# Where the matmul operands lie in SBUF: all of them first, each buffer on a multiple of 2048 bytes

## The chip, the core and the metric

The kernel runs on one core of a Trainium2 chip. The metric is the device time of one execution in microseconds (us), taken as the median of three runs; the time is that of the one core. Beside it stands one execution that was taken by the hardware profiler, from which all rows below come.

## What is computed

A gated graph unit is applied three times to each of 16 batches of 512 nodes with 256 features, and the result is added to the input and normalised. The reference, cut to that:

```python
h = x                                            # 16 x 512 x 256
for _ in range(3):
    a_in  = jnp.einsum('nm,bmd->bnd', in_mat, h)     # in_mat = out_mat = adj, 512 x 512
    a_out = jnp.einsum('nm,bmd->bnd', out_mat, h)
    av = jnp.concatenate([a_in, a_out], axis=-1)
    z  = jax.nn.sigmoid(_lin(av, w3_w, w3_b) + _lin(h, u3_w, u3_b))
    r  = jax.nn.sigmoid(_lin(av, w4_w, w4_b) + _lin(h, u3_w, u3_b))
    hv = jnp.tanh(_lin(av, w5_w, w5_b) + _lin(r * h, u5_w, u5_b))
    h  = (1.0 - z) * h + z * hv
return _layernorm(x + h, axis=-1)
```

Because `in_mat` and `out_mat` are the same matrix, the two halves of w3, w4 and w5 are added once, and each acts as one 256 x 256 matrix on `a = adj h`.

## The kernel before

**Units.** Batches are worked on in pairs, slot 0 and slot 1, and the three steps of the two slots alternate: step 0 of slot 0, step 0 of slot 1, step 1 of slot 0, and so on. One step of one slot is a unit, numbered k = 0 to 5 in a pair; units with even k work on slot 0, those with odd k on slot 1. There are 8 pairs and 48 units. The first and the last pair are written out with small differences; the rest is a loop on every engine.

**Numbers in two parts.** TensorE multiplies in float32r. Each operand is kept as a high part, rounded by ScalarE, and a low part, the rest, taken by VectorE; `product` (L426 to L430) makes three matmuls of one product: high by high, low by high, high by low. The stationary operand of a matmul (128 x 128) comes first in the code, the moving one (128 x 512) second. In the profile's rows the moving operand's name stands first: `bank<-hT_hi,u3T_hi` moves `hT_hi` past the weights `u3T_hi`, and is one matmul of line 428, 429 or 430.

**A unit on TensorE** has 84 matmuls of 128 x 512, in the order of lines 500 to 524, always two halves j of the output features:

- u3 (12 matmuls): moving the state `hT_hi[s]`, `hT_lo[s]`, weights `u3T`
- w4 (12) and w3 (12): moving `aT_hi`, `aT_lo`, weights `w4T`, `w3T`
- w5 (12): moving `aT`, weights `w5T`
- u5 (12): moving `rh_hi`, `rh_lo`, weights `u5T`, into the banks that w5 has begun
- the adjacency of the next unit (24): moving `adjT_hi`, `adjT_lo`, weights (stationary) `nat_hi[s]`, `nat_lo[s]` of the other slot

The order of the instructions of every engine is written out by hand, with a semaphore for each hand-over. ScalarE copies banks out, rounds and takes the sigmoids and tanh; VectorE takes the low parts (`aT_lo` L676, `rh_lo` L870, `hT_lo` L671, `nat_lo` L879), adds, gates and block-transposes; small DMAs on SyncE's queue carry the transposed blocks from `h_blocks` to `nat`.

**Buffers.** `sb(name, shape)` takes SBUF in the order of the calls, so that a buffer begins where the one before it ended, with each size rounded up to 32 bytes. `to_row` is a filler that brings the first matmul operand, `adjT_hi`, to byte 18432 of each partition, which is 9 times 2048. A weight buffer has 2048 bytes in each partition, `nat`, `hT`, `aT` and `rh` 4096 each, `adjT` 8192. In the kernel before, small buffers lie between the operands:

```python
        ident = sb("ident", [P, P])                          # 512 bytes
        nat_hi.append(sb("nat_hi1", [P, NT * D], F32R))
...
        small = sb("small", [P, 32])                         # 128 bytes
...
        moment_space = sb("moment_space", [P, 32])           # 128 bytes
...
        stats = [sb(f"stats{s}", [P, NT, 6]) for s in range(SLOTS)]   # 2 x 96 bytes
        hT_hi.append(sb("hT_hi1", [P, DT, N], F32R))
```

By these sizes the buffers begin at these remainders. Names with 0 and 1 are the slots'.

| buffers | role on TensorE | start mod 2048 before | mod 256 before | start mod 2048 with the change |
|---|---|---|---|---|
| adjT, aT, hT0 (hi and lo) | moving | 0 | 0 | 0 |
| u3T, w4T, u5T, nat0 | weights | 0 | 0 | 0 |
| nat1 | weights | 512 | 0 | 0 |
| rh | moving | 512 | 0 | 0 |
| w5T | weights | 640 | 128 | 0 |
| w3T | weights | 768 | 0 | 0 |
| hT1 | moving | 960 | 192 | 0 |
| x_in, x_mixed, x_res, x_blocks, h_blocks, nat, hT (float32), y, u_sb, r_sb, z_sb, v_sb, rh, change | of the other engines and DMAs | 960 | 192 | 1056 |
| adj_in | transposed at the start | 1184 | 160 | 1280 |

Of the kernel before, what the change touches and what calls it, by code (L numbers as in the profile page):

```python
# [52 lines left out]
def gated_graph_steps_kernel(nc: bass.Bass, x, adj, w3_w, w3_b, u3_w, u3_b, w4_w, w4_b,  # L53
                             w5_w, w5_b, u5_w, u5_b, out):
    F32 = mybir.dt.float32
    F32R = mybir.dt.float32r
# [3 lines left out]
    P = 128  # L60
    B, N, D = x.shape
    STEPS = 3
    SLOTS = 2
    PAIRS = B // SLOTS
    UNITS = STEPS * SLOTS
    NT = N // P
    DT = D // P
# [33 lines left out]
    with ctx:  # L101
        def sb(name, shape, dt=F32):
            return ctx.enter_context(nc.sbuf_tensor(name, shape, dt))
# [5 lines left out]
        WEIGHTS = ("u3", "w4", "w3", "w5", "u5")  # L109
        BIASES = ("w3", "w4", "w5", "u3", "u5")  # L110
# [3 lines left out]
        def pair_of(name, shape, dt):  # L114
            return [sb(f"{name}{s}", shape, dt) for s in range(SLOTS)]
# [1 line left out]
        sb("to_row", [P, (-RESERVED % ROW) // 4])  # L117
        adjT_hi = sb("adjT_hi", [P, NT, N], F32R)
        adjT_lo = sb("adjT_lo", [P, NT, N], F32R)
        wT_hi, wT_lo = {}, {}  # L120
        for w in ("u3", "w4", "u5"):
            wT_hi[w] = sb(f"{w}T_hi", [P, DT, D], F32R)
            wT_lo[w] = sb(f"{w}T_lo", [P, DT, D], F32R)
        nat_hi = [sb("nat_hi0", [P, NT * D], F32R)]
        nat_lo = [sb("nat_lo0", [P, NT * D], F32R)]
        hT_hi = [sb("hT_hi0", [P, DT, N], F32R)]
        hT_lo = [sb("hT_lo0", [P, DT, N], F32R)]
        aT_hi = sb("aT_hi", [P, DT, N], F32R)
        aT_lo = sb("aT_lo", [P, DT, N], F32R)

        ident = sb("ident", [P, P])
        nat_hi.append(sb("nat_hi1", [P, NT * D], F32R))
        nat_lo.append(sb("nat_lo1", [P, NT * D], F32R))
        rh_hi = sb("rh_hi", [P, DT, N], F32R)
        rh_lo = sb("rh_lo", [P, DT, N], F32R)

        small = sb("small", [P, 32])
        bias_in = small[:, 0:10].rearrange("p (b t) -> p b t", t=DT)
        bias = small[:, 10:16].rearrange("p (g t) -> p g t", t=DT)
        minus_half = small[:, 16:20]  # L140
        minus_mean = small[:, 20:24]
        wT_hi["w5"] = sb("w5T_hi", [P, DT, D], F32R)
        wT_lo["w5"] = sb("w5T_lo", [P, DT, D], F32R)

        moment_space = sb("moment_space", [P, 32])
        moments = [moment_space[:, 8 * s:8 * s + 8].rearrange("p (t m) -> p t m", m=2) for s in range(SLOTS)]
        var_eps = [moment_space[:, 16 + 4 * s:20 + 4 * s] for s in range(SLOTS)]
        rstd = [moment_space[:, 24 + 4 * s:28 + 4 * s] for s in range(SLOTS)]
        wT_hi["w3"] = sb("w3T_hi", [P, DT, D], F32R)
        wT_lo["w3"] = sb("w3T_lo", [P, DT, D], F32R)  # L150

        stats = [sb(f"stats{s}", [P, NT, 6]) for s in range(SLOTS)]
        hT_hi.append(sb("hT_hi1", [P, DT, N], F32R))
        hT_lo.append(sb("hT_lo1", [P, DT, N], F32R))

        x_in = pair_of("x_in", [P, NT, D], F32)
        x_mixed = pair_of("x_mixed", [P, NT, D], F32)
# [771 lines left out]
```

## Time and profile before

| | |
|---|---|
| median of 3 runs | 951.02 us (950.61 to 951.09) |
| the profiled execution | 950.59 us, of which its span is 948.8 us |
| TensorE busy (matmul) | 932.7 us, 98% of the span |
| VectorE busy | 814.4 us, 86% |
| ScalarE busy | 471.6 us, 50% |
| granted TensorE clock, mean of the span | 0.994 of full speed (2.4 GHz) |

The span runs from the first to the last instruction; 1.8 us of the execution lie around it. Matmuls overlap one another, so that the mean duration of one in a row (0.39 us) is longer than the distance from the start of one to the start of the next; a stage's pace is read from the starts. Times in rows are us from the start of the span unless marked ns.

### The profile page before, as it was taken

The page shows a single profiled execution, that of the slowest core. Times are in us where ns is not written, and L with a number is a line of the kernel's source. Part 1 is how long each engine was busy: PE and PEld are TensorE (multiplying, and loading weights), DVE is VectorE, ACT ScalarE, POOL GpSimd, SP SyncE. Part 2 cuts the span into 40 slices and gives each one's busy share as a digit, 9 for nine tenths or more (in the row PEclk, how much of TensorE's full clock was granted, in tenths as well). Part 3 has the DMA queues.
Part 4 walks back from the last instruction along what each step waited for, and adds up shares of the span by engine and source line. Part 5 has one row for each costly group of instructions (what it writes and reads, how often), then busy time and mean ns, then how long its engine had stood idle before and what let it go on. Part 6 is the DMA issues. An engine that isn't in the chain of part 4 may idle for free.

```text
span 948.8 us, 11675 instructions
## 1 busy us (share of the span) xinstructions
PE 932.7 (98%) x4098; PEld 765.8 (81%) x4098; DVE 814.4 (86%) x1366; ACT 471.6 (50%) x794; POOL 31.0 (3%) x37
## 2 busy tenths in 40 slices
PE   8999999999999999999999999999999999999994
PEld 7888888888888888888888888888888888888883
DVE  6878799888998889978898888988889888898877
ACT  5544555455544554455445554555445544554443
POOL 1000000000000000000000000000000000000005
PEclk9999999999999999999999999999999999999997
DMA  6321232223222322233223412243113321231111
GB/s 201 88 67 45 56 78 88 67 68 81 50 88 66 98 57 44 88 86 91 44 44 98 120 47 44 46 129 91 44 44 82 117 66 44 64 92 45 45 35 55
DMA packets 67360, 68.90 MB, mean 73 GB/s; under 512 B 5264, under 2 KB 62608, under 8 KB 67344
## 3 DMA queue, kind: packets, MB, share of 16 engines
q1 hardware_dynamic: 67184, 68.70, 26.8%
q8 instruction: 8, 0.13, 0.0%
q14 instruction: 8, 0.07, 0.0%
q0 software_dynamic: 160, 0.01, 0.0%
HBM read 19.40 MB, written 8.39 MB: 29 GB/s over the span
## 4 chain that ended last, share of the span: by engine, by line
PE 97%; POOL 1%; DMA 1%; issue 1%; DVE 1%; ACT 0%; POOLq 0%; SPq 0%; DVEq 0%
PE bank L428 32%; PE bank L430 32%; PE bank L429 32%; DMA adj_in<-in_adj_dram 1%; PE bank L464 0%; POOL hT L419 0%; POOL x_mixed L416 0%; DVE rh_lo L870 0%; POOL moment_space L404 0%; DVE y L842 0%; POOLq L101 0%; DVE bank L862 0%; ACT r_sb L610 0%; ACT z_sb L622 0%; DVE rh L866 0%
## 5 line engine op out<-in xcount | busy, mean ns | idle before, releaser
L562 ACT CAST aT_hi<-bank 128x512 fp32r<-128x512 f32 x96 | 56.6, 589 | 198.8 <-PE bank L430 198.8
L428 PE MATMUL bank<-adjT_hi,nat_hi 128*128 128x512 f32 x384 | 149.5, 389 | 0.0
L430 PE MATMUL bank<-adjT_hi,nat_lo 128*128 128x512 f32 x384 | 149.4, 389 | 0.0
L429 PE MATMUL bank<-adjT_lo,nat_hi 128*128 128x512 f32 x384 | 149.4, 389 | 0.0
L862 DVE TENSOR_TENSOR bank<-bank,u_sb 128x512 f32<-128x512 f32 x96 | 66.7, 699 | 84.6 <-PE bank L430 82.4
L590 ACT ACTIVATE v_sb<-bank,small 128x512 f32<-128x512 f32 x96 | 66.3, 690 | 85.4 <-PE bank L430 85.4
L743 DVE STREAM_TRANSPOSE h_blocks<-hT 128x512 f32<-128x512 f32 x94 | 101.9, 1084 | 0.0
L610 ACT ACTIVATE r_sb<-bank,small 128x512 f32<-128x512 f32 x96 | 65.7, 689 | 56.6 <-DVE bank L862 56.6
L597 ACT COPY u_sb<-bank 128x512 f32<-128x512 f32 x96 | 56.3, 587 | 73.8 <-PE bank L430 73.8
L428 PEld LDWEIGHTS bank<-adjT_hi,nat_hi 128*128 128x128 f32 x384 | 72.1, 188 | 15.0
L430 PEld LDWEIGHTS bank<-adjT_hi,nat_lo 128*128 128x128 f32 x384 | 72.1, 188 | 15.0
L429 PEld LDWEIGHTS bank<-adjT_lo,nat_hi 128*128 128x128 f32 x384 | 72.1, 188 | 14.9
L622 ACT ACTIVATE z_sb<-bank,small 128x512 f32<-128x512 f32 x96 | 61.9, 689 | 33.3 <-DVE bank L874 33.3
L726 DVE TENSOR_TENSOR change<-v_sb,hT 128x512 f32<-128x512 f32 x94 | 64.4, 685 | 13.9 <-ACT v_sb L590 13.9
L428 PE MATMUL bank<-aT_hi,w5T_hi 128*128 128x512 f32 x192 | 76.1, 396 | 0.0
L429 PE MATMUL bank<-aT_lo,w5T_hi 128*128 128x512 f32 x192 | 75.9, 395 | 0.0
L428 PE MATMUL bank<-rh_hi,u5T_hi 128*128 128x512 f32 x192 | 75.7, 394 | 0.0
L430 PE MATMUL bank<-aT_hi,w5T_lo 128*128 128x512 f32 x192 | 75.7, 394 | 0.0
L428 PE MATMUL bank<-hT_hi,u3T_hi 128*128 128x512 f32 x192 | 75.3, 392 | 0.0
L430 PE MATMUL bank<-hT_hi,u3T_lo 128*128 128x512 f32 x192 | 75.2, 392 | 0.0
L429 PE MATMUL bank<-hT_lo,u3T_hi 128*128 128x512 f32 x192 | 75.2, 392 | 0.0
L430 PE MATMUL bank<-rh_hi,u5T_lo 128*128 128x512 f32 x192 | 75.2, 391 | 0.0
(99 smaller groups left out, 1928.5 us busy)
## 6 DMA issues: line engine op xcount, KB each, us to landing
nat<-h_blocks SPq DMA_DIRECT2D x188, 128.0 KB, 2.6
x_in<-in_x_dram SPq DMA_DIRECT2D x16, 512.0 KB, 4.1
x_res<-x_in SPq DMA_DIRECT2D x16, 512.0 KB, 3.8
x_mixed<-in_x_dram SPq DMA_DIRECT2D x15, 512.0 KB, 3.7
hT<-x_blocks SPq DMA_DIRECT2D x60, 128.0 KB, 2.7
out_dram<-y SPq DMA_DIRECT2D x15, 512.0 KB, 4.9
adj_in<-in_adj_dram SPq DMA_DIRECT2D x2, 512.0 KB, 5.2
change<-in_L_gnn_u_w_dram SPq DMA_DIRECT2D x2, 256.0 KB, 7.8
```

The source lines that it names most:

```text
L428: nc.tensor.matmul(bank[:, :], w_hi, m_hi, start=first, stop=False)
L429: nc.tensor.matmul(bank[:, :], w_hi, m_lo, start=False, stop=False)
L430: return nc.tensor.matmul(bank[:, :], w_lo, m_hi, start=False, stop=last)
L562: nc.scalar.copy(aT_hi[:, j, :], ra_bank[j][:, :]).then_inc(a_hi_ready, 1)
L590: nc.scalar.activation(v_sb[:, j, :], v_bank[j][:, :], ACT.Tanh, bias=bias[:, 2, j:j + 1]).then_inc(v_ready, 1)
L597: nc.scalar.copy(u_sb[:, j, :], u_bank[j][:, :]).then_inc(u_copied, 1)
L610: nc.scalar.activation(r_sb[:, j, :], ra_bank[j][:, :], ACT.Sigmoid, bias=bias[:, 1, j:j + 1]).then_inc(r_ready, 1)
L622: nc.scalar.activation(z_sb[:, j, :], z_bank[j][:, :], ACT.Sigmoid, bias=bias[:, 0, j:j + 1]).then_inc(z_ready, 1)
L726: nc.vector.tensor_tensor(change[:, j, :], v_sb[:, j, :], hT[s][:, j, :], ALU.subtract).then_inc(diff_ready, 1)
L743: nc.vector.transpose(h_blocks[s][:, :].rearrange("p (b t d i) -> p d b t i", b=QUADS, t=NT, d=DT)[:, j], hT[s][:, j, :].rearrange("p (t j ...
L862: nc.vector.tensor_tensor(ra_bank[j][:, :], ra_bank[j][:, :], u_sb[:, j, :], ALU.add).then_inc(r_summed, 1)
```

## The change

The calls of `sb` are put in another order. All buffers whose names end in `_hi` or `_lo` come first, one behind the other, and the small buffers follow them; the two spaces that held several small tables, `small` and `moment_space`, become separate buffers. Since each operand buffer's size is a multiple of 2048, each begins at a multiple of 2048. Nothing else is changed: every engine has the same instructions in the same order with the same waits, and only the addresses in them differ. The float32 buffers behind the small ones begin 96 bytes later than before.

```diff
         adjT_hi = sb("adjT_hi", [P, NT, N], F32R)
         adjT_lo = sb("adjT_lo", [P, NT, N], F32R)
-        wT_hi, wT_lo = {}, {}
-        for w in ("u3", "w4", "u5"):
-            wT_hi[w] = sb(f"{w}T_hi", [P, DT, D], F32R)
-            wT_lo[w] = sb(f"{w}T_lo", [P, DT, D], F32R)
-        nat_hi = [sb("nat_hi0", [P, NT * D], F32R)]
-        nat_lo = [sb("nat_lo0", [P, NT * D], F32R)]
-        hT_hi = [sb("hT_hi0", [P, DT, N], F32R)]
-        hT_lo = [sb("hT_lo0", [P, DT, N], F32R)]
+        wT_hi = {w: sb(f"{w}T_hi", [P, DT, D], F32R) for w in WEIGHTS}
+        wT_lo = {w: sb(f"{w}T_lo", [P, DT, D], F32R) for w in WEIGHTS}
+        nat_hi = pair_of("nat_hi", [P, NT * D], F32R)
+        nat_lo = pair_of("nat_lo", [P, NT * D], F32R)
+        hT_hi = pair_of("hT_hi", [P, DT, N], F32R)
+        hT_lo = pair_of("hT_lo", [P, DT, N], F32R)
         aT_hi = sb("aT_hi", [P, DT, N], F32R)
         aT_lo = sb("aT_lo", [P, DT, N], F32R)
-
-        ident = sb("ident", [P, P])
-        nat_hi.append(sb("nat_hi1", [P, NT * D], F32R))
-        nat_lo.append(sb("nat_lo1", [P, NT * D], F32R))
         rh_hi = sb("rh_hi", [P, DT, N], F32R)
         rh_lo = sb("rh_lo", [P, DT, N], F32R)
 
-        small = sb("small", [P, 32])
...
-        wT_hi["w5"] = sb("w5T_hi", [P, DT, D], F32R)
-        wT_lo["w5"] = sb("w5T_lo", [P, DT, D], F32R)
-
-        moment_space = sb("moment_space", [P, 32])
...
-        wT_hi["w3"] = sb("w3T_hi", [P, DT, D], F32R)
-        wT_lo["w3"] = sb("w3T_lo", [P, DT, D], F32R)
-
-        stats = [sb(f"stats{s}", [P, NT, 6]) for s in range(SLOTS)]
-        hT_hi.append(sb("hT_hi1", [P, DT, N], F32R))
-        hT_lo.append(sb("hT_lo1", [P, DT, N], F32R))
+        ident = sb("ident", [P, P])
+        bias_in = sb("bias_in", [P, len(BIASES), DT])
+        bias = sb("bias", [P, 3, DT])
+        minus_half = sb("minus_half", [P, NT])
+        minus_mean = sb("minus_mean", [P, NT])
+        moments = pair_of("moments", [P, NT, 2], F32)
+        var_eps = pair_of("var_eps", [P, NT], F32)
+        rstd = pair_of("rstd", [P, NT], F32)
+        stats = pair_of("stats", [P, NT, 6], F32)
 
         x_in = pair_of("x_in", [P, NT, D], F32)
```

## Rows read from the trace of the kernel before

**Rows 1.** The page: span, TensorE, granted clock in 40 slices, chain that ended last.

```profile
span 948.8 us, 11675 instructions
...
PE 932.7 (98%) x4098; PEld 765.8 (81%) x4098; DVE 814.4 (86%) x1366; ACT 471.6 (50%) x794; POOL 31.0 (3%) x37
...
PEclk9999999999999999999999999999999999999997
...
PE 97%; POOL 1%; DMA 1%; issue 1%; DVE 1%; ACT 0%; POOLq 0%; SPq 0%; DVEq 0%
```

**Rows 2.** What TensorE waited for in the whole span: total us, times, longest.

```profile
PE bank L530 <- DVE hT L783: 5.3, 2, 3.8
PE bank L470 <- POOL ident L383: 2.0, 1, 2.0
PE bank L464 <- DMA adj_in<-in_adj_dram: 0.9, 1, 0.9
PE bank L477 <- DMA x_in<-in_x_dram: 0.3, 1, 0.3
```

**Rows 3.** Windows, adjacency with nat1 then nat0: length, each engine's busy time, clock.

```profile
core 0: us, PE busy (x) PEld busy (x) DVE busy (x) ACT busy (x) POOL busy (x), PEclk, DMA share, GB/s
...
414.98:420.42 5.44, 5.44 (x25) 4.50 (x24) 5.37 (x10) 1.28 (x2) 0.00 (x0) 1.00 0.00 0
434.24:439.68 5.44, 5.44 (x26) 4.50 (x25) 5.37 (x10) 1.28 (x2) 0.00 (x0) 1.00 0.00 0
```

**Rows 4.** Windows of the u3 stage in four units, slots 0, 1, 0, 1.

```profile
401.27:403.99 2.72, 2.72 (x14) 2.25 (x12) 2.65 (x6) 1.18 (x2) 0.00 (x0) 1.00 0.00 0
420.42:423.22 2.80, 2.80 (x13) 2.25 (x12) 2.68 (x6) 1.18 (x2) 0.00 (x0) 1.00 0.00 0
439.68:442.40 2.72, 2.72 (x14) 2.25 (x13) 2.62 (x4) 1.18 (x2) 0.00 (x0) 1.00 0.00 0
458.83:461.63 2.80, 2.80 (x14) 2.25 (x12) 2.65 (x4) 1.18 (x2) 0.00 (x0) 1.00 0.00 0
```

**Rows 5.** Windows: w4 in slots 0 and 1, then w3 and u5 (slot 0).

```profile
403.99:406.71 2.72, 2.72 (x14) 2.25 (x12) 0.70 (x1) 2.05 (x4) 0.00 (x0) 1.00 0.46 89
423.22:425.96 2.74, 2.74 (x13) 2.25 (x12) 0.70 (x1) 2.05 (x4) 0.00 (x0) 1.00 0.48 99
406.71:409.44 2.73, 2.73 (x14) 2.25 (x13) 2.37 (x4) 1.82 (x4) 0.00 (x0) 1.00 0.95 237
412.23:414.98 2.75, 2.75 (x13) 2.25 (x12) 2.25 (x5) 0.83 (x2) 0.00 (x0) 1.00 0.02 8
```

**Rows 6.** Windows of the w5 stage in four units and in the last unit.

```profile
409.44:412.23 2.79, 2.79 (x13) 2.26 (x12) 2.70 (x6) 2.46 (x5) 0.00 (x0) 1.00 0.66 238
447.84:450.64 2.80, 2.80 (x14) 2.26 (x12) 2.71 (x6) 2.47 (x5) 0.00 (x0) 1.00 0.06 19
467.10:469.89 2.79, 2.79 (x13) 2.26 (x12) 2.71 (x6) 1.42 (x3) 0.00 (x0) 1.00 0.42 90
927.97:930.77 2.80, 2.80 (x13) 2.26 (x12) 2.80 (x4) 0.52 (x2) 2.80 (x4) 1.00 0.00 0
```

**Rows 7.** Windows: one unit of slot 0, one of slot 1, then 46 units.

```profile
401.27:420.42 19.15, 19.15 (x85) 15.78 (x84) 16.04 (x28) 9.62 (x16) 0.00 (x0) 1.00 0.30 82
420.42:439.68 19.26, 19.26 (x86) 15.77 (x85) 16.57 (x28) 9.62 (x16) 0.00 (x0) 1.00 0.30 82
36.35:919.71 883.36, 883.36 (x3866) 725.49 (x3864) 766.55 (x1278) 443.04 (x742) 14.19 (x14) 1.00 0.26 70
```

**Rows 8.** Timeline of VectorE: start, us, instruction.

```profile
402.24 0.68 DVE L676 TENSOR_TENSOR aT_lo<-bank,aT_hi 128x512 fp32r<-128x512 f32 x1
...
408.97 1.46 DVE L870 TENSOR_TENSOR rh_lo<-rh,rh_hi 128x512 fp32r<-128x512 f32 x2
```

**Rows 9.** Groups of VectorE by form: busy us, mean ns, idle before.

```profile
L870 DVE TENSOR_TENSOR rh_lo<-rh,rh_hi 128x512 fp32r<-128x512 f32 x96 | 66.7, 700 | 4.1
...
L676 DVE TENSOR_TENSOR aT_lo<-bank,aT_hi 128x512 fp32r<-128x512 f32 x96 | 65.5, 682 | 5.2 <-ACT aT_hi L562 5.2
```

**Rows 10.** Groups of TensorE: the transposes of adj_in and of x_in.

```profile
L464 PE MATMUL bank<-ident,adj_in 128*128 128x128 f32 x16 | 2.2, 278 | 0.9 <-DMA adj_in<-in_adj_dram 0.9
...
L477 PE MATMUL bank<-ident,x_in 128*128 128x128 f32 x8 | 1.1, 279 | 0.3 <-DMA x_in<-in_x_dram 0.3
```

More of the change, by code:

```diff
@@ L134, in gated_graph_steps_kernel @@
         rh_hi = sb("rh_hi", [P, DT, N], F32R)
         rh_lo = sb("rh_lo", [P, DT, N], F32R)
-        small = sb("small", [P, 32])
[L138 to L141, printed above, removed]
-        wT_hi["w5"] = sb("w5T_hi", [P, DT, D], F32R)
-        wT_lo["w5"] = sb("w5T_lo", [P, DT, D], F32R)
-        moment_space = sb("moment_space", [P, 32])
@@ L146, in gated_graph_steps_kernel @@
-        moments = [moment_space[:, 8 * s:8 * s + 8].rearrange("p (t m) -> p t m", m=2) for s in range(SLOTS)]
-        var_eps = [moment_space[:, 16 + 4 * s:20 + 4 * s] for s in range(SLOTS)]
-        rstd = [moment_space[:, 24 + 4 * s:28 + 4 * s] for s in range(SLOTS)]
-        wT_hi["w3"] = sb("w3T_hi", [P, DT, D], F32R)
-        wT_lo["w3"] = sb("w3T_lo", [P, DT, D], F32R)
-        stats = [sb(f"stats{s}", [P, NT, 6]) for s in range(SLOTS)]
-        hT_hi.append(sb("hT_hi1", [P, DT, N], F32R))
```

## The prediction

> **What bounds the kernel now.** I read the page first: TensorE is busy for 932.7 of 948.8 us, the granted clock stands at 9 tenths or more (2.4 GHz) in every slice but the last, and 97% of the chain that ended last is TensorE [rows 1]. Then I read what TensorE waits for: four waits at the start and the end, 8.5 us together, and none in the 46 units between them [rows 2]. In those 46 units it is busy for all of 883.36 us at clock 1.00 [rows 7]. So the time of the loop is the number of matmuls times the distance from one start to the next, and an address can move the time only by moving that distance.
>
> So I looked for the distance, stage by stage, in windows that begin with the first matmul of a stage and end with the first of the next. The adjacency with `nat1` as weights and that with `nat0` both take 5.44 us for 24 matmuls, 226.7 ns each [rows 3]. At that pace 12 matmuls take 2.72 us and a unit of 84 takes 19.04. The u3 stage takes 2.72 us in both units of slot 0 that I picked and 2.80 in both of slot 1 [rows 4]: same weights, same count, nearly the same work on the other engines (VectorE 2.62 to 2.68 us, ScalarE 1.18, no DMA in all four). What differs is the state buffer that moves, `hT0` at remainder 0 or `hT1` at 960. The w4 stage behind it takes 2.72 us in slot 0 and 2.74 in slot 1, though its own buffers are the same in both; w3 takes 2.73 and u5 2.75 [rows 5]. The w5 stage takes 2.79 to 2.80 us in every unit, whichever slot [rows 6].
>
> The reader is to see in [rows 6] that this does not come from the neighbours. The DMA share goes from 0.66 to 0.06, 0.42 and 0.00, ScalarE's busy time from 2.47 to 0.52, GpSimd's from nothing to the whole stage, and the length stays within 0.01 us.
>
> Put beside the table of buffers, the long stages are those that move `hT1` (960) or take `w5T` as weights (640). The others that begin off 2048 cost nothing that I can find in their own stage: `nat1` at 512 [rows 3], `w3T` at 768 (2.73 us, of which the excess sits in the last matmul, next to w5) and `rh` at 512, where u5's 0.03 us over 2.72 follows w5 as w4's 0.02 follows the slow u3 [rows 5]. Remainders 640 and 960 are the two that are not multiples of 256 either. I take the excess as a price of the address, paid in the stage and for a few matmuls behind it.
>
> **What the change does to it.** No instruction, wait or transfer is added, removed or moved, so there are only three terms.
>
> First, `hT1` comes to remainder 0, where `hT0` is. A unit of slot 1 now pays 2.80 - 2.72 = 0.08 us in u3 and 2.74 - 2.72 = 0.02 in w4: 0.10 us, which is also 19.26 less 19.15, to the rounding [rows 4, 5, 7]. There are 24 such units: 2.4 us.
>
> Second, `w5T` comes to remainder 0, where `u3T` and `w4T` are. Every unit now pays 0.07 to 0.08 us in w5, 0.03 in u5 and up to 0.01 in w3, 0.11 together, which is 19.15 less 19.04 [rows 5 to 7]. There are 48 units: 5.4 us, which lies between 48 times 0.10 (4.8) and 0.12 (5.8).
>
> Checked from the other side: 46 units take 883.36 us where 46 times 19.04 is 875.84, so 7.52 us are above the pace of the aligned stages. The first unit adds 0.11 and the last 0.21, for 7.84 us in all [rows 7]. That is the sum I use.
>
> Third, the buffers of the other engines move from remainder 960 to 1056. They are no multiple of 256 before or after, but they fall from a multiple of 64 to one of 32 only. The nearest rows: TensorE's transposes read `adj_in` at 1184, itself a multiple of 32 only, in 278 ns, and `x_in` at 960 in 279 [rows 10]. VectorE's low parts of two buffers at 0 and of 512 and 960 take 682 and 700 ns [rows 9], 2.6% apart. If all VectorE's work grew by that, the 766.55 us of the 46 units would become 786, and 883 are there [rows 7], so the loop hides it. On the path it would count only behind the start of the last unit at 919.71, where 29 us are left: 0.8 us at the most. I take 0, as the transposes say, and keep 0.8 for the upper end.
>
> The cover must hold when TensorE runs faster. The closest hand-over is `aT_lo` to w4: VectorE ends the second half at 402.92 and w4 begins at 403.99, 1.07 us later [rows 5, 8]. A shorter u3 in slot 1 takes 0.08 of such a margin, and brings it to what slot 0 has now. `rh_lo` is ready at 410.43, and u5 begins at 412.23; the 1.80 us become 1.72 [rows 5, 8]. If VectorE were later by more than 1.07 us in that chain, each further 0.1 us would cost 4.8 us over 48 units. Nothing in the change makes it so.
>
> **A rule that speaks against it.** [rows 4] give 226.7 ns and 233 ns for two stages that differ in the address. The Trainium skill, SBUF — State Buffer, "Who interferes with whom", says that TensorE never waits on anyone at its SBUF ports, and "Operand start alignment" there asks only for a multiple of the element size. TensorE: Matmul & The Clock Gate, "Back-to-back issue gap", gives an isolated gap that follows from the columns alone, 215.8 ns at 512 columns as an estimate from it. None of them has a place for an address; by them the change would be worth nothing and the time would stay at 951.0. The trace agrees neither with the gap nor with its being the same for every stage.
>
> **The rivals.** *Placement is neutral.* The long stages would be long for what they are: w5 as the stage behind which the banks change hands, u3 in odd units as the place in the pair. For it speaks that w5 is long in every unit. Against it, u3 alternates with the slot while the work around it stays the same [rows 4], and w5's length ignores its neighbours [rows 6]. Then the time is 951.0.
>
> *Only one of the two sources goes.* If w5's excess belongs to the stage and hT1's to the address, 2.4 us are won: 948.6. The other way round, 5.4: 945.6. For it speaks that the two do not look alike: hT1 is moved, w5T is loaded as weights, and one excess is even over its 12 matmuls while the other is not. Against it, both are the remainders that 256 does not divide.
>
> *The common start does harm.* Where both operands of each matmul begin at the same remainder, the two readings could get in each other's way, and spreading would have been the better choice. The price, if each matmul went to the pace of u3 in slot 1 (2.80 / 12 = 233.3 ns): 6.6 ns times 4032 is 27 us, less the 7.8, so 970. It decides from 2.4 ns per matmul on, where it outweighs the gain and 1.9 us more. Against it: adj with nat0, hT0 with u3T, and aT with w4T are such pairs now, both at remainder 0, at different distances from each other, and run at 226.7 [rows 3 to 5].
>
> **How the numbers follow.** The forecast, both excesses gone, gets 0.86: span 948.8 - 7.8 = 941.0, the profiled execution 950.59 - 7.84 = 942.75, and since the median of the runs lay 0.43 above that execution, 943.2 for the median. Only one source goes: 0.06. Neutral: 0.05. Harm: 0.03. About 0.2%, 1.9 us, is what a measurement of this kernel can tell from no change. Faster by more (below 949.1) holds the first two cases, 0.92, though 948.6 only just; same 0.05; slower 0.03. The range goes from 941.8, which is the forecast less 0.4 for the upper count of w5, 0.4 for the lowest run beside the median and some tenths between runs, to 946.0, which takes in the case in which hT1's excess stays, the 0.8 us behind the last unit, and some tenths between runs.
>
> **What would show it.** Right: u3 in slot 1, w4 behind it, w5 and u5 all at 2.72 us; units of both slots at 19.04; 46 units at 875.8; TensorE without new waits. The first step is wrong if u3 still alternates, the second if w5 stays at 2.79, the third if VectorE's groups grow by more than 18 ns or a wait on `aT_lo` appears. The prediction as a whole fails if any stage that is at 2.72 now leaves it, since 4032 matmuls then pay.

## The result and the profile after

The kernel with the change takes 942.64 us (median of 4 runs, 942.34 to 942.89), the kernel before 950.82 beside it (4 runs): a ratio of 0.9914, with a 95% interval of 0.9897 to 0.9932. The forecast was 943.2 with a range of 941.8 to 946.0.

The page of the kernel with the change, for [rows 1]:

```profile
span 940.9 us, 11675 instructions
...
PE 925.7 (98%) x4098; PEld 766.7 (81%) x4098; DVE 814.3 (87%) x1366; ACT 471.8 (50%) x794; POOL 30.9 (3%) x37
...
PE 97%; POOL 1%; DMA 1%; issue 1%; DVE 1%; ACT 0%; POOLq 0%; SPq 0%; DVEq 0%
```

The reader is to see that TensorE lost 7.0 us of busy time and the span 7.9, that VectorE and ScalarE kept theirs (814.3 and 471.8 us), and that the chain is what it was. All line numbers behind the buffers are 15 lower than before.

Windows of the kernel with the change: the u3 stage in slot 0 and in slot 1, w4 behind the latter, then w3, w5, u5 and the adjacency in a unit of slot 0, and the same 46 units as in [rows 7]:

```profile
397.85:400.57 2.72, 2.72 (x13) 2.25 (x12) 2.65 (x6) 1.18 (x2) 0.00 (x0) 1.00 0.00 0
416.89:419.61 2.72, 2.72 (x13) 2.25 (x12) 2.66 (x6) 1.18 (x2) 0.00 (x0) 1.00 0.00 0
419.61:422.33 2.72, 2.72 (x13) 2.25 (x12) 0.70 (x1) 2.05 (x4) 0.00 (x0) 1.00 0.44 89
403.29:406.01 2.72, 2.72 (x13) 2.25 (x12) 2.35 (x4) 1.81 (x4) 0.00 (x0) 1.00 1.00 243
406.01:408.73 2.72, 2.72 (x13) 2.25 (x12) 2.63 (x5) 2.39 (x5) 0.00 (x0) 1.00 0.69 247
408.73:411.45 2.72, 2.72 (x13) 2.25 (x12) 2.33 (x5) 0.91 (x2) 0.00 (x0) 1.00 0.00 0
411.45:416.89 5.44, 5.44 (x25) 4.50 (x24) 5.37 (x10) 1.28 (x2) 0.00 (x0) 1.00 0.00 0
36.09:911.93 875.84, 875.84 (x3865) 725.23 (x3864) 766.38 (x1278) 443.13 (x742) 14.19 (x14) 1.00 0.26 71
```

Every stage that stood above 2.72 us in [rows 4], [rows 5] and [rows 6] is now at it, and the 46 units take the 875.84 us that 46 times 19.04 gives. That is 7.52 us of the 7.9. The start of the first of these units is 0.26 us earlier than before (36.09 for 36.35), and from the start of the last unit to the end of the span there are 28.97 us for 29.08.

What TensorE waited for in the whole span, for [rows 2]:

```profile
PE bank L515 <- DVE hT L768: 5.4, 2, 3.9
PE bank L455 <- POOL ident L368: 2.0, 1, 2.0
PE bank L449 <- DMA adj_in<-in_adj_dram: 0.2, 1, 0.2
```

No wait has come up in the loop.

### The profile page after: what moved, and what is told of

Its sections match the earlier page's. It is cut to its first block, busy times and chain, and to the rows that moved or that the text cites. A ratio compares the mean times of both kernels' runs of the same rounds, so it can differ in the third digit from the quotient of the medians.

```text
span 940.9 us, 11675 instructions
## 1 busy us (share of the span) xinstructions
PE 925.7 (98%) x4098; PEld 766.7 (81%) x4098; DVE 814.3 (87%) x1366; ACT 471.8 (50%) x794; POOL 30.9 (3%) x37
## 4 chain that ended last, share of the span: by engine, by line
PE 97%; POOL 1%; DMA 1%; issue 1%; DVE 1%; ACT 0%; POOLq 0%; SPq 0%; DVEq 0%
PE bank L415 32%; PE bank L413 32%; PE bank L414 32%; DMA adj_in<-in_adj_dram 1%; PE bank L449 0%; POOL hT L404 0%; POOL x_mixed L401 0%; DVE rh_lo L855 0%; POOL rstd L389 0%; POOLq L101 0%; DVE y L827 0%; DVE bank L847 0%; ACT r_sb L595 0%; ACT z_sb L607 0%; DVE rh L851 0%
## 5 line engine op out<-in xcount | busy, mean ns | idle before, releaser
L575 ACT ACTIVATE v_sb<-bank,bias 128x512 f32<-128x512 f32 x96 | 66.2, 690 | 80.0 <-PE bank L415 80.0
L595 ACT ACTIVATE r_sb<-bank,bias 128x512 f32<-128x512 f32 x96 | 65.7, 689 | 56.0 <-DVE bank L847 56.0
L607 ACT ACTIVATE z_sb<-bank,bias 128x512 f32<-128x512 f32 x96 | 61.8, 690 | 33.3 <-DVE bank L859 33.3
L413 PE MATMUL bank<-aT_hi,w4T_hi 128*128 128x512 f32 x192 | 74.8, 389 | 0.0
L415 PE MATMUL bank<-aT_hi,w4T_lo 128*128 128x512 f32 x192 | 74.7, 389 | 0.0
L414 PE MATMUL bank<-aT_lo,w4T_hi 128*128 128x512 f32 x192 | 74.7, 389 | 0.0
L413 PE MATMUL bank<-aT_hi,w3T_hi 128*128 128x512 f32 x192 | 74.7, 389 | 0.0
L414 PE MATMUL bank<-aT_lo,w3T_hi 128*128 128x512 f32 x192 | 74.7, 389 | 0.0
L415 PE MATMUL bank<-aT_hi,w3T_lo 128*128 128x512 f32 x192 | 74.7, 389 | 0.0
```

What stands on the lines that cost most here:

```text
L413: nc.tensor.matmul(bank[:, :], w_hi, m_hi, start=first, stop=False)
L414: nc.tensor.matmul(bank[:, :], w_hi, m_lo, start=False, stop=False)
L415: return nc.tensor.matmul(bank[:, :], w_lo, m_hi, start=False, stop=last)
L575: nc.scalar.activation(v_sb[:, j, :], v_bank[j][:, :], ACT.Tanh, bias=bias[:, 2, j:j + 1]).then_inc(v_ready, 1)
L595: nc.scalar.activation(r_sb[:, j, :], ra_bank[j][:, :], ACT.Sigmoid, bias=bias[:, 1, j:j + 1]).then_inc(r_ready, 1)
L607: nc.scalar.activation(z_sb[:, j, :], z_bank[j][:, :], ACT.Sigmoid, bias=bias[:, 0, j:j + 1]).then_inc(z_ready, 1)
```

## The experiments

The prediction took each long stage to pay for the remainder of its own address modulo 256. The first rival was that the excess belongs to the stage; the second that two operands with the same start get in each other's way. The first three runs test what pays, the later ones what about the address it is. Where nothing else is said, the edit is made to the kernel with the change.

**The state of slot 1 alone.** The buffers `hT_hi1` and `hT_lo1` go behind the others, to remainder 960; all other operands stay on multiples of 2048.

```diff
-        hT_hi = pair_of("hT_hi", [P, DT, N], F32R)
-        hT_lo = pair_of("hT_lo", [P, DT, N], F32R)
+        hT_hi = [sb("hT_hi0", [P, DT, N], F32R)]
+        hT_lo = [sb("hT_lo0", [P, DT, N], F32R)]
...
         rh_lo = sb("rh_lo", [P, DT, N], F32R)
+        sb("to_960", [P, 960 // 4])
+        hT_hi.append(sb("hT_hi1", [P, DT, N], F32R))
+        hT_lo.append(sb("hT_lo1", [P, DT, N], F32R))
```

> The kernel with the change, but the slot 1 state (hT_hi1, hT_lo1) is put at remainder 960 again, by a filler behind the other operands. Address theory: u3 of slot 1 goes back to 2.80 us and w4 behind it to 2.74, 0.10 us in each of 24 units; all else stays at 2.72. Span 940.9 + 2.4 = 943.3, median about 945.0, 0.6% under the kernel before. Theory that only w5's place mattered and the slot's excess came with it: 942.6.

Windows of this kernel: u3 in slot 0, u3 and w4 in slot 1, w5 in slot 1, and the 46 units:

```profile
399.84:402.56 2.72, 2.72 (x13) 2.25 (x12) 2.65 (x6) 1.17 (x2) 0.00 (x0) 1.00 0.00 0
...
418.88:421.68 2.80, 2.80 (x13) 2.24 (x12) 2.65 (x6) 1.18 (x2) 0.00 (x0) 1.00 0.00 0
421.68:424.42 2.74, 2.74 (x13) 2.25 (x12) 0.70 (x1) 2.05 (x4) 0.00 (x0) 1.00 0.53 103
...
427.14:429.86 2.72, 2.72 (x13) 2.25 (x12) 2.63 (x5) 2.39 (x5) 0.00 (x0) 1.00 0.68 238
...
37.08:915.22 878.14, 878.14 (x3866) 725.05 (x3864) 766.77 (x1278) 442.56 (x742) 14.17 (x14) 1.00 0.27 71
```

The 46 units hold 23 of slot 1 and take 2.30 us more than with the change: 0.10 each, as expected. The span is 944.3, a microsecond over the 943.3 expected, since its loop starts later: the second unit begins at 37.08, not 36.09, and TensorE waits 1.3 us for `adj_in` at the start. The median is 945.8 us, where about 945.0 was expected; the ratio to the kernel before is 0.9949 (0.9936 to 0.9963).

**The weights w5T alone**, to remainder 640, all other operands on multiples of 2048.

```diff
-        wT_hi = {w: sb(f"{w}T_hi", [P, DT, D], F32R) for w in WEIGHTS}
-        wT_lo = {w: sb(f"{w}T_lo", [P, DT, D], F32R) for w in WEIGHTS}
+        wT_hi = {w: sb(f"{w}T_hi", [P, DT, D], F32R) for w in WEIGHTS if w != "w5"}
+        wT_lo = {w: sb(f"{w}T_lo", [P, DT, D], F32R) for w in WEIGHTS if w != "w5"}
...
         rh_lo = sb("rh_lo", [P, DT, N], F32R)
+        sb("to_640", [P, 640 // 4])
+        wT_hi["w5"] = sb("w5T_hi", [P, DT, D], F32R)
+        wT_lo["w5"] = sb("w5T_lo", [P, DT, D], F32R)
```

> The kernel with the change, but w5T (high and low) is put at remainder 640 again. Address theory: w5 goes back to 2.79 us and u5 to 2.75 in all 48 units, 0.11 us each; the span is 940.9 + 5.4 = 946.3, the median about 948.0. u3 and w4 stay at 2.72 in both slots. Theory that w5's excess needs the other spread buffers too (rh at 512 behind it): less than 5.4, between 942.6 and 948.

Windows of this kernel: w5, then u5, in a unit of slot 0, u3 in slot 1, and the 46 units:

```profile
408.90:411.70 2.80, 2.80 (x14) 2.26 (x12) 2.71 (x6) 2.48 (x5) 0.00 (x0) 1.00 0.68 239
411.70:414.45 2.75, 2.75 (x13) 2.25 (x12) 2.25 (x5) 0.83 (x2) 0.00 (x0) 1.00 0.01 2
...
419.89:422.61 2.72, 2.72 (x13) 2.25 (x12) 2.65 (x6) 1.18 (x2) 0.00 (x0) 1.00 0.00 0
...
36.82:917.88 881.06, 881.06 (x3866) 725.76 (x3865) 766.46 (x1278) 442.98 (x742) 14.18 (x14) 1.00 0.26 70
```

5.22 us over 46 units is 0.113 us each, 5.4 in 48. The median is 948.14 us, against 948.0 expected (ratio 0.9974, 0.9963 to 0.9984). The two sources add up to the gain, and neither needs the other.

**The place of the stage.** In the kernel before, `w3T` and `w5T` change places, so that w5T is at 768 and w3T at 640.

```diff
-        wT_hi["w5"] = sb("w5T_hi", [P, DT, D], F32R)
-        wT_lo["w5"] = sb("w5T_lo", [P, DT, D], F32R)
+        wT_hi["w3"] = sb("w3T_hi", [P, DT, D], F32R)
+        wT_lo["w3"] = sb("w3T_lo", [P, DT, D], F32R)
...
-        wT_hi["w3"] = sb("w3T_hi", [P, DT, D], F32R)
-        wT_lo["w3"] = sb("w3T_lo", [P, DT, D], F32R)
+        wT_hi["w5"] = sb("w5T_hi", [P, DT, D], F32R)
+        wT_lo["w5"] = sb("w5T_lo", [P, DT, D], F32R)
```

> The kernel before, with the places of w3T and w5T exchanged: w5T at remainder 768, w3T at 640. Address theory: the long stage moves with the address: w3 takes 2.79 us, w5 about 2.75 (the few matmuls behind the slow ones), u5 2.72; the time stays within 1 us of the kernel before. Theory that the excess belongs to the stage: w5 stays at 2.79 and w3 at 2.73.

Windows of this kernel: w3, w5 and u5 in a unit of slot 0:

```profile
406.96:409.76 2.80, 2.80 (x14) 2.26 (x12) 2.43 (x4) 1.89 (x4) 0.00 (x0) 1.00 0.83 226
409.76:412.51 2.75, 2.75 (x14) 2.25 (x12) 2.66 (x6) 2.42 (x5) 0.00 (x0) 1.00 0.69 249
412.51:415.23 2.72, 2.72 (x14) 2.25 (x12) 2.23 (x4) 0.80 (x2) 0.00 (x0) 1.00 0.01 5
```

The long stage moved with the address: w3 is at 2.80 us (2.73 in [rows 5]), w5 at 2.75, u5 at 2.72. One run took 950.86 us, as the kernel before. The rival that the stage is long by itself is out.

**All operands moved together, by 256 and by 128 bytes.** The filler ahead of the first operand grows (256 here, 128 in the other run).

```diff
-        sb("to_row", [P, (-RESERVED % ROW) // 4])
+        sb("to_row", [P, ((-RESERVED % ROW) + 256) // 4])
```

> The kernel with the change, with all operands moved up by 256 bytes, so that each begins at remainder 256 of 2048. Theory that only multiples of 256 matter: every stage at 2.72 us, median 942.6 as with the change. Theory that the row of 2048 matters (a moving block of 2048 bytes then lies across two rows): each matmul that moves such a block pays up to 6.6 ns, up to 27 us in all, 970.

> The kernel with the change, with all operands moved up by 128 bytes, so that each begins at remainder 128 of 256. Theory A, each operand pays for its own address: all 4032 matmuls are long, by at least the 6.6 ns of a moving operand (27 us: 969) and by up to 9 ns more for the weights (37 us: 1006). Theory B, moving operand and weights get in each other's way only when their remainders differ: every stage stays at 2.72 us, and the median at 942.6.

By 256 bytes the median is 942.75 us (ratio 0.9914, 0.9898 to 0.9929): no operand needs to begin at a multiple of 2048. By 128 it is 943.06 (0.9921, 0.9904 to 0.9939), and this is where the prediction's theory, that an address has its own price (969 and more here), fell. Windows of the kernel at 128: u3 and w5 in slot 0, and the 46 units:

```profile
398.71:401.43 2.72, 2.72 (x13) 2.25 (x12) 2.64 (x6) 1.18 (x2) 0.00 (x0) 1.00 0.00 0
...
406.87:409.59 2.72, 2.72 (x13) 2.25 (x12) 2.63 (x5) 2.40 (x5) 0.00 (x0) 1.00 0.67 236
...
36.95:912.79 875.84, 875.84 (x3865) 725.22 (x3864) 766.37 (x1278) 443.08 (x742) 14.19 (x14) 1.00 0.27 71
```

All 4032 matmuls have operands off 256 and none pays. `w5T` is at 128 here as it was at 640, and w5 takes 2.72 us instead of 2.80. What is left as a cause is the difference between the two operands.

**Weights at four remainders, all moving operands at 0.** In one kernel w5T is at 32, nat1 at 64, nat0 at 128 and w4T at 192, modulo 256.

```diff
         rh_lo = sb("rh_lo", [P, DT, N], F32R)
+        sb("to_32", [P, 32 // 4])
+        wT_hi["w5"] = sb("w5T_hi", [P, DT, D], F32R)
+        wT_lo["w5"] = sb("w5T_lo", [P, DT, D], F32R)
+        sb("to_64", [P, 32 // 4])
+        nat_hi = [None, sb("nat_hi1", [P, NT * D], F32R)]
+        nat_lo = [None, sb("nat_lo1", [P, NT * D], F32R)]
+        sb("to_128", [P, 64 // 4])
+        nat_hi[0] = sb("nat_hi0", [P, NT * D], F32R)
+        nat_lo[0] = sb("nat_lo0", [P, NT * D], F32R)
+        sb("to_192", [P, 64 // 4])
+        wT_hi["w4"] = sb("w4T_hi", [P, DT, D], F32R)
+        wT_lo["w4"] = sb("w4T_lo", [P, DT, D], F32R)
```

> The kernel with the change, with four weight buffers at other remainders of 256: w5T at 32, nat1 at 64, nat0 at 128, w4T at 192; all moving operands at 0. Theory that 256 is the unit: each of the four stages is long, as w5 was at 128 (2.79 us for 12, 0.11 with what follows); the adjacency, 24 matmuls, goes from 5.44 to about 5.6 in both slots. Theory that 64 is the unit: only w5 at 32 is long. Theory that 128 is the unit would let nat0 at 128 be free, against what w5T at 640 showed.

Windows of this kernel: w4, w3 and w5 in slot 0, the adjacency with nat1, then that with nat0:

```profile
406.77:409.52 2.75, 2.75 (x14) 2.25 (x12) 0.70 (x1) 2.07 (x4) 0.00 (x0) 1.00 0.49 95
409.52:412.25 2.73, 2.73 (x14) 2.25 (x13) 2.37 (x4) 1.81 (x4) 0.00 (x0) 1.00 0.82 224
412.25:415.04 2.79, 2.79 (x14) 2.25 (x12) 2.70 (x6) 2.46 (x5) 0.00 (x0) 1.00 0.69 251
...
417.76:423.36 5.60, 5.60 (x25) 4.51 (x24) 5.46 (x10) 1.28 (x2) 0.00 (x0) 1.00 0.00 0
...
437.11:442.70 5.59, 5.59 (x26) 4.53 (x24) 5.52 (x10) 1.28 (x2) 0.00 (x0) 1.00 0.00 0
```

All four are long, as expected if 256 is the unit, but w4 least: 0.03 us over 2.72, where w5 has 0.07. The other weights at 0 do not pay but for a few hundredths behind a long stage. One run took 956.34 us.

**Moving operands at three remainders, all weights at 0.** rh is at 32, hT0 at 64, hT1 at 128.

```diff
+        sb("to_32", [P, 32 // 4])
         rh_hi = sb("rh_hi", [P, DT, N], F32R)
         rh_lo = sb("rh_lo", [P, DT, N], F32R)
+        sb("to_64", [P, 32 // 4])
+        hT_hi = [sb("hT_hi0", [P, DT, N], F32R)]
+        hT_lo = [sb("hT_lo0", [P, DT, N], F32R)]
+        sb("to_128", [P, 64 // 4])
+        hT_hi.append(sb("hT_hi1", [P, DT, N], F32R))
+        hT_lo.append(sb("hT_lo1", [P, DT, N], F32R))
```

> The kernel with the change, with three moving operands at other remainders of 256: rh at 32, hT0 at 64, hT1 at 128; all weights at 0. Theory that 256 is the unit: u3 takes 2.80 us in both slots, as hT1 at 192 did, and u5 about 2.80 too. Theory that a moving operand pays only off 128: u3 is 2.80 in slot 0 and 2.72 in slot 1, u5 2.80. Theory that it pays for each smaller power of two that it misses: u5 longest, then slot 0, then slot 1.

Windows of this kernel: u3, w4 and u5 in slot 0, u3 in slot 1:

```profile
401.99:404.75 2.76, 2.76 (x13) 2.25 (x12) 2.65 (x6) 1.18 (x2) 0.00 (x0) 1.00 0.00 0
404.75:407.52 2.77, 2.77 (x13) 2.25 (x12) 0.70 (x1) 2.07 (x4) 0.00 (x0) 1.00 0.47 97
...
412.96:415.77 2.81, 2.81 (x14) 2.25 (x13) 2.38 (x5) 0.91 (x2) 0.00 (x0) 1.00 0.00 0
...
421.24:424.04 2.80, 2.80 (x14) 2.25 (x13) 2.67 (x6) 1.18 (x2) 0.00 (x0) 1.00 0.00 0
```

Slot 1 at 128 is long and slot 0 at 64 less so; the order fits none of the three expectations, which all went by the address of one operand. In the windows of the stages themselves it does fit the difference, moving less weights, modulo 256. A moving operand at 64 over weights at 0 has the difference 64, and so have weights at 192 under a moving operand at 0 (0 - 192 = 64): these two stages are the mild ones, 2.76 and 2.75 us. hT1 at 192 and nat1 at 64 both have 192, and pay 0.08 us in 12 and 0.16 in 24, the same.

With the stage behind, the two kinds part. w4 behind hT0 at 64 takes 2.77 us, 0.05 over 2.72; w3 behind w4T at 192 has 0.01, and that sits in its last matmul, next to w5. So a difference of 64 costs 0.09 us together where the moving operand is off, and 0.03 where the weights are. That a price is paid goes by the difference; how high it is does not go by the difference alone. One run took 952.38 us.

**A pair at the same remainder amid others.** u3T, hT0 and hT1 go to 128, all else stays at 0.

```diff
+        sb("to_128", [P, 128 // 4])
+        wT_hi["u3"] = sb("u3T_hi", [P, DT, D], F32R)
+        wT_lo["u3"] = sb("u3T_lo", [P, DT, D], F32R)
+        hT_hi = pair_of("hT_hi", [P, DT, N], F32R)
+        hT_lo = pair_of("hT_lo", [P, DT, N], F32R)
```

> The kernel with the change, with u3T and both states (hT0, hT1) at remainder 128 of 256 and all else at 0. Difference theory: within u3 the moving operand and the weights have the same remainder, so u3 stays at about 2.72 us in both slots; only the two borders pay, where the last adjacency matmul moves adjT (0) while u3T (128) is loaded, and the last u3 matmul moves hT (128) while w4T (0) is loaded: some 0.03 us each with what follows, 0.02 to 0.08 us in a unit, 1 to 4 us over 48 units, median 943.5 to 946.5. Theory that every operand off 256 pays: u3 at 2.80 us or more in every unit and 0.02 in w4, 4.8 us, 947.4.

Windows of this kernel: u3 in slot 0, the adjacency behind that unit, u3 in slot 1, and the 46 units:

```profile
398.29:401.02 2.73, 2.73 (x14) 2.26 (x12) 2.64 (x6) 1.18 (x2) 0.00 (x0) 1.00 0.00 0
...
411.90:417.35 5.45, 5.45 (x26) 4.50 (x24) 5.38 (x10) 1.28 (x2) 0.00 (x0) 1.00 0.00 0
417.35:420.08 2.73, 2.73 (x14) 2.26 (x12) 2.65 (x6) 1.18 (x2) 0.00 (x0) 1.00 0.00 0
...
36.15:912.91 876.76, 876.76 (x3866) 725.64 (x3864) 766.39 (x1278) 443.25 (x742) 14.19 (x14) 1.00 0.26 71
```

0.92 us over 46 units is 0.02 us in a unit, the low end of what was expected of the borders; 12 long matmuls would have been 0.08 and more. The median is 943.38 us (0.9923, 0.9910 to 0.9937), a tenth under the range expected. The borders say which weights are the partner, and the kernel with w5T at 640 shows it. Its weight loads, then its matmuls, at the border of w3 and w5 (start, us, instruction):

```profile
408.45 0.19 PEld L418 LDWEIGHTS bank<-aT_hi,w3T_lo 128*128 128x128 f32 x1
408.67 0.19 PEld L416 LDWEIGHTS bank<-aT_hi,w5T_hi 128*128 128x128 f32 x1
408.90 0.19 PEld L417 LDWEIGHTS bank<-aT_lo,w5T_hi 128*128 128x128 f32 x1
```

```profile
408.44 0.39 PE L417 MATMUL bank<-aT_lo,w3T_hi 128*128 128x512 f32 x1
408.67 0.40 PE L418 MATMUL bank<-aT_hi,w3T_lo 128*128 128x512 f32 x1
408.90 0.40 PE L416 MATMUL bank<-aT_hi,w5T_hi 128*128 128x512 f32 x1
409.14 0.40 PE L417 MATMUL bank<-aT_lo,w5T_hi 128*128 128x512 f32 x1
```

The load for the next matmul begins when the present one begins: w5T_hi is loaded from 408.67 on while w3T_lo's matmul streams aT. So the two reads that run side by side are the moving operand and the next weights. The last matmul of w3, whose own weights are at 0, is already part of the excess of the w5 stage: the next start follows it by 233 ns, by the nanoseconds of the trace, where those before it follow by 226 and 227. In the kernel with the pair at 128 the last adjacency matmul and the last of u3 are longer in the same way, by 5.8 ns over the pace of 226.7 in the mean of the units; each has its own weights at the remainder of what it moves, and only the next weights differ.

**The kernel before with other fillers.** Its order is kept; `small` and `moment_space` grow to 256 bytes each and 64 bytes follow `stats`, so that w5T begins at 768, w3T at 1024 and hT1 at 1280.

```diff
-        small = sb("small", [P, 32])
+        small = sb("small", [P, 64])
-        moment_space = sb("moment_space", [P, 32])
+        moment_space = sb("moment_space", [P, 64])
...
         stats = [sb(f"stats{s}", [P, NT, 6]) for s in range(SLOTS)]
+        sb("to_256", [P, 64 // 4])
```

> The kernel before, with its small buffers and its order kept, but with the fillers grown so that w5T begins at remainder 768, w3T at 1024 and hT1 at 1280 of 2048, all multiples of 256. Theory that only the difference modulo 256 matters: every stage at 2.72 us, the whole gain, 942.6. Theory that grouping or the 2048 is part of it: between 942.6 and 950.7.

Window of the 46 units in this kernel:

```profile
36.19:912.02 875.83, 875.83 (x3865) 725.22 (x3864) 766.40 (x1278) 443.01 (x742) 14.19 (x14) 1.00 0.25 71
```

The median is 942.82 us (0.9919, 0.9906 to 0.9933): 320 bytes of filler give the whole gain. Neither the grouping nor the 2048 is part of it.

**Other differences.** Weights stay at 0; the moving operands go to 16, 96 and 160 in one kernel, to 4, 224 and 48 in the other. For 4, 16 and 48 the buffer is a slice of a longer one, as `hT_hi0` here.

```diff
-        hT_hi = pair_of("hT_hi", [P, DT, N], F32R)
+        hT_hi = [sb("hT_hi0", [P, DT * N + 8], F32R)[:, 1:1 + DT * N].rearrange("p (d n) -> p d n", d=DT)]
```

> The kernel with the change, with moving operands at other remainders of 256 while all weights stay at 0: hT0 at 16, hT1 at 96, rh at 160. Difference theory: u3 long in both slots and u5 long, by 2 to 7 ns a matmul: 2.75 to 2.80 us for 12. If the pace of 226.7 ns is itself a collision of two equal starts, a small difference such as 16 bytes could be shorter than 2.72.

> As the scan with 16, 96 and 160, with hT0 at 4, hT1 at 224 and rh at 48. Difference theory: u3 in slot 1 and u5 long, 2.75 to 2.80 us. Slot 0 at 4 bytes tells whether any difference costs, or one of a line of 16 or 32 bytes and more only: 2.72 if so, about 2.80 if not.

Windows of the kernel with 16, 96 and 160: u3 in slot 0 (16), u5 (160), u3 in slot 1 (96):

```profile
402.49:405.27 2.78, 2.78 (x13) 2.25 (x12) 2.67 (x6) 1.18 (x2) 0.00 (x0) 1.00 0.00 0
...
413.46:416.27 2.81, 2.81 (x14) 2.26 (x13) 2.38 (x5) 0.91 (x2) 0.00 (x0) 1.00 0.01 2
...
421.72:424.54 2.82, 2.82 (x14) 2.26 (x13) 2.66 (x6) 1.18 (x2) 0.00 (x0) 1.00 0.00 0
```

Windows of the kernel with 4, 224 and 48: u3 in slot 0 (4), u5 (48), u3 in slot 1 (224):

```profile
403.27:406.12 2.85, 2.85 (x13) 2.27 (x12) 2.66 (x6) 1.18 (x2) 0.00 (x0) 1.00 0.00 0
...
414.30:417.10 2.80, 2.80 (x13) 2.26 (x12) 2.38 (x5) 0.92 (x2) 0.00 (x0) 1.00 0.00 1
422.57:425.37 2.80, 2.80 (x13) 2.25 (x12) 2.65 (x6) 1.17 (x2) 0.00 (x0) 1.00 0.00 0
```

Each difference costs, the smallest most; three of the five windows that were expected at 2.75 to 2.80 us hold to it, the others take 2.81 and 2.82. None brought a stage under 2.72 us, so the hope for a shorter pace at 16 bytes fell. The runs took 953.7 and 955.0 us, one each. All differences that were tried, with the time of 12 matmuls in the window of the stage alone, without what follows it (half the window for the adjacency):

| moving less weights, mod 256 | us of 12 matmuls |
|---|---|
| 0 | 2.72 |
| 4 | 2.85 |
| 16 | 2.78 |
| 32 | 2.81 |
| 48 | 2.80 |
| 64 | 2.75 (weights moved), 2.76 (moving operand moved) |
| 96 | 2.82 |
| 128 | 2.80 (moving), 2.80 (w5T), 2.80 (nat0) |
| 160 | 2.81 |
| 192 | 2.80 (moving), 2.80 (nat1) |
| 224 | 2.80 (moving), 2.79 (w5T) |

## Why the prediction was right, and where its reason was wrong

**The bound and the two terms held.** The time was to move by the distance between starts alone, and did. The term of hT1 (0.10 us in 24 units) and that of w5T (0.11 in 48) came out at 0.10 and 0.113 when each was put back alone (48 times 0.11 is 5.3; the 5.4 of the prediction is what 0.113 gives). The sum of 7.84 us stands against 7.9 in the span. The profiled execution took 942.71 us where 942.75 was forecast; the median lies 0.07 below it, not 0.43 above as before, and that is most of what 943.2 missed. The "four waits" of the prediction are four rows, with five waits by their counts.

**At the two ends the agreement is luck.** The sum had 0.21 us for the last unit, which is all of its excess. But the chain that ended last leaves TensorE for VectorE behind that unit's w4 stage, before and with the change (start, us, what):

```profile
925.45 0.71 DVE bank L862
```

```profile
917.57 0.71 DVE bank L847
```

So only the 0.10 of its u3 and w4 counts, and 0.11 was won there. With hT1 alone put back, the stretch from the start of the last unit to the end takes 29.08 us as before; with w5T alone put back, 28.98, as with the change (by the nanoseconds of the traces). The first unit gave 0.10 of its 0.11 (19.44 us before, 19.34 now). The rest is a start that the sum did not have: the first unit begins at 16.75 us instead of 16.91. That start lies anywhere from 16.75 to 17.75 us in the runs above, so that the total could as well have missed by a microsecond.

**The third term held.** VectorE's `aT_lo` and `rh_lo` groups take 683 and 700 ns where [rows 9] have 682 and 700. From the start of the last unit to the end it is 0.11 us shorter, not up to 0.8 longer. The 18 ns between the two groups, which the prediction took as a bound for the address, do not come from it: `rh_hi` and `rh_lo` went from 512 to 0 and `rh` from 960 to 1056, and the time stayed at 700.

In the groups of the kernel with the change the transposes of [rows 10] have longer means, 350 ns for `adj_in` and 292 for `x_in`. The trace speaks for the clock behind it, not for the address. Its record of TensorE's clock begins with full speed (2.4 GHz) at 4.72 us before, and at 6.97 us with the change. The first eight transposes of `adj_in`, from 5.01 us on, now take 421 ns each, as those of `hT` do at the end, where the record has half speed (1.2 GHz); the other eight of the same buffer, from 8.10 us on, take 272 to 328, as all sixteen did before. The loop begins earlier all the same.

**The cover held**, with the margins that were worked out. Timeline of VectorE in the kernel with the change:

```profile
398.82 0.68 DVE L661 TENSOR_TENSOR aT_lo<-bank,aT_hi 128x512 fp32r<-128x512 f32 x1
...
405.56 1.47 DVE L855 TENSOR_TENSOR rh_lo<-rh,rh_hi 128x512 fp32r<-128x512 f32 x2
```

`aT_lo` ends at 399.50 and w4 starts at 400.57, still 1.07 us later; `rh_lo` ends at 407.03 and u5 starts at 408.73, 1.70 us where 1.72 was forecast.

**The step that failed** is the reading behind the terms: "I take the excess as a price of the address". No address has a price by itself. With all operands at 128 nothing is paid, and with one of them at 0 it is. The price is paid where the moving operand and the weights that are being loaded meanwhile differ modulo 256. In the kernel before, both readings name the same two buffers, because their partners, u3T and aT, happen to lie at 0; the trace of before could not tell them apart, and the forecast is the same under both, since the change makes every difference 0. That the number came out with a wrong reason is luck in the choice of the edit: for the kernel at 128 the same reason gave 969 and more, and 943.06 was measured. The remark that 640 and 960 "are the two that are not multiples of 256" found the right unit.

It also follows that the rival of the common start had things the wrong way round: what it feared as a collision is the one arrangement that is free. Its evidence against, three such pairs at 226.7 ns, was the better reading of the trace, and with nat1, w3T and rh at 512 and 768, free too, it could have led to the difference.

The Trainium skill, SBUF — State Buffer, "Who interferes with whom", gives TensorE two read ports, one for the moving operand and one for the weights, that are independent. The runs do not agree: with w5T at 640 and every other operand on a multiple of 2048, the 12 matmuls of w5 take 2.80 us for 2.72.

**Open** is what makes the unit 256 bytes, in SBUF or on the way from it; what sets the height of the price; and why the uneven stages echo in some matmuls behind them. So is the pace of 226.7 ns itself, which no arrangement tried here went below.

## What to carry to other kernels

Where a loop is bound by matmuls back to back, let the moving operands and the weights begin at the same remainder modulo 256 in each partition; this costs some bytes of filler and no instruction. It is shown here for float32r matmuls of 128 x 512 in one kernel on one core; no run tried another type or shape. A stage that is slower than another of the same shape, the same in each round and whatever the other engines do, is a sign to look at the addresses: take the window from the first matmul of the stage to the first of the next, since the duration of single matmuls hides it. When several explanations name the same buffers, move both operands together once; that run told apart what the trace of before could not.

## What the runs showed of the hardware

A difference of 4 bytes, one element, was the dearest: 2.85 us for 12 matmuls, 10.8 ns more for each than at equal remainders. The prices are steady to a hundredth of a microsecond over units in which DMA and ScalarE do different work. Whether the moving operand or the weights lie off makes no difference to whether a price is paid, but it does to its height once the stage behind is counted: a difference of 64 costs 0.09 us with the moving operand off and 0.03 with the weights off, one of 128 costs 0.09 (hT1 at 128, in u3 and w4) and 0.11 (w5T at 640, in w3, w5 and u5).
